# Causal attention on one core: value products in runs of two rounds, sixteen exponential buffers, other tiles placed one by one

**Profiler page.** How to read it: one execution, slowest core, us unless ns; L and a number is a source line. 1 busy time by engine, 2 the same in 40 slices (tenths; PEclk the granted TensorE clock), 3 DMA queues, 4 the chain that set the end, 5 groups by cost and what they waited for, 6 DMA issues and landing times. The chain is left out here.

```text
span 6529.1 us, 101602 instructions
## 1 busy us (share of the span) xinstructions
PE 5865.2 (90%) x29700; PEld 2741.1 (42%) x29700; DVE 4215.3 (65%) x6934; ACT 2697.6 (41%) x5424; POOL 1252.0 (19%) x681
## 2 busy tenths in 40 slices
PE   7699999999997886999999999979897989678889
PEld 3223333333333552233333333336554555466655
DVE  5688787877862236887878878622345632798832
ACT  1046666666673221566666666732221111000011
POOL 1598700000000112000000000001131100577710
PEclk9789999999998997899999999989998999777799
DMA  6412200000002123000000000021101110000011
GB/s 182 123 57 79 67 19 30 17 30 21 27 4 89 55 83 122 23 23 29 18 30 17 30 24 24 4 82 50 48 10 54 39 47 29 27 20 19 20 37 32
DMA packets 216345, 283.99 MB, mean 43 GB/s; under 512 B 17186, under 2 KB 188196, under 8 KB 207140
## 3 DMA queue, kind: packets, MB, share of 16 engines
q1 hardware_dynamic: 198180, 246.14, 12.1%
q0 software_dynamic: 4064, 25.18, 1.1%
q10 hardware_dynamic: 13600, 6.56, 0.3%
HBM read 183.19 MB, written 94.11 MB: 42 GB/s over the span
## 5 line engine op out<-in xcount | busy, mean ns | idle before, releaser
L351 DVE TENSOR_REDUCE a_piece_max<-a_first_ps 128x1 f32<-128x512 f32 (+3 forms) x4608 | 2676.2, 640 | 643.5 <-PE a_first_ps L244 397.5
L323 ACT ACTIVATE a_exps<-a_second_ps 128x512 f32<-128x512 f32 (+3 forms) x4608 | 2243.0, 566 | 1306.1 <-PE a_second_ps L257 809.1
L241 PE MATMUL a_first_ps<-a_k_rows,a_q_rows 96*128 96x512 bf16 (+3 forms) x4608 | 1730.7, 379 | 129.9 <-DMA a_v_cols<-v_cols 98.3
L257 PE MATMUL a_second_ps<-a_q_rows,a_k_rows 98*128 98x512 bf16 (+3 forms) x4608 | 1557.6, 365 | 41.1 <-ACT a_exps L323 27.5
L270 PE MATMUL a_acc_ps<-a_exps,a_v_cols 128*32 128x512 f32 (+3 forms) x9216 | 1213.6, 572 | 0.0
L241 PEld LDWEIGHTS a_first_ps<-a_k_rows,a_q_rows 96*128 96x128 bf16 x4608 | 449.7, 98 | 1410.7 <-DVE a_piece_max L351 1060.4
L257 PEld LDWEIGHTS a_second_ps<-a_q_rows,a_k_rows 98*128 98x128 bf16 x4608 | 444.5, 98 | 589.0 <-ACT a_exps L323 332.0
L888 POOL MEMSET m_spread<- 16x256 f32 x2 | 0.6, 302 | 3038.0 <-POOLq L1960 3038.0
L1034 PE MATMUL f_up_ps<-f_xt,f_wi 128*128 128x512 f32 x896 | 406.7, 597 | 9.8 <-DMA f_bias_out<-in_L_ffn_down_bias_dram 9.8
L1045 PE MATMUL f_y_ps<-f_wd,f_act_t 128*128 128x256 f32 x1792 | 392.1, 379 | 0.0
L1045 PEld LDWEIGHTS f_y_ps<-f_wd,f_act_t 128*128 128x128 f32 x1792 | 338.3, 190 | 46.5 <-issue 1.9
(11 more groups left out here) (216 smaller groups left out, 5322.0 us busy)
## 6 DMA issues: line engine op xcount, KB each, us to landing
v_cols<-p_v_tiles SPq DMA_DIRECT2D x16, 1024.0 KB, 7.1
a_v_cols<-v_cols SPq DMA_DIRECT2D x32, 512.0 KB
f_raw<-x SPq DMA_DIRECT2D x32, 512.0 KB, 4.5
q_parts<-p_parts SPq DMA_DIRECT2D x32, 384.0 KB, 2.7
k_parts<-p_parts SPq DMA_DIRECT2D x32, 384.0 KB, 2.8
a_q_rows<-q_parts SPq DMA_DIRECT2D x32, 384.0 KB
a_k_rows<-k_parts SPq DMA_DIRECT2D x32, 384.0 KB
x<-f_y SPq DMA_DIRECT2D x24, 512.0 KB, 3.2
```

Source lines behind the costliest of these rows:

```text
L241: done = pe.matmul(first_ps[:, j % FS, 0:width], q_rows[0:ROWS, h.slot, qt * P:(qt + 1) * P], k_rows[0:ROWS, h.slot, k0:k0 + width], start ...
L257: done = pe.matmul(second_ps[:, slot, start:BANK], k_rows[0:ROWS + 2, h.slot, kt * P:(kt + 1) * P], q_rows[0:ROWS + 2, h.slot, q0 + start: ...
L323: nc.scalar.activation(exps[:, t % NE, start:BANK], second_ps[:, t % NS, start:BANK], ACT.Exp, scale=HD ** -0.5).then_inc(exp_ready, 1)
L351: nc.vector.reduce_max(piece_max[:, qt, piece:piece + 1], first_ps[:, j % FS, 0:width], AX.X).then_inc(first_read, 1)
```

**Timings so far.**

| what | value |
|---|---|
| median of 3 runs | 6530.19 us (6528.11 to 6543.3) |
| span of the profiled execution | 6529.1 us |
| TensorE (PE) busy | 5865.2 us (90%) |
| VectorE (DVE) busy | 4215.3 us (65%) |
| ScalarE (ACT) busy | 2697.6 us (41%) |
| maxima of first-pass tiles, DVE line 351 | 4608 instructions, 2676.2 us |
| exponentials, ACT line 323 | 4608 instructions, 2243.0 us |
| value products, PE line 270 | 9216 instructions (two for a product), 1213.6 us |

**Computes.**

```python
Q, K, V = (to_heads(Q), to_heads(K), to_heads(V))      # B=1, H=16, S=4096, d_k=16
scores = jnp.einsum('bhqd,bhkd->bhqk', Q, K) / jnp.sqrt(jnp.float32(d_k))
causal = jnp.tril(jnp.ones((S, S), dtype=bool))
scores = jnp.where(causal, scores, -jnp.inf)
attn = jax.nn.softmax(scores, axis=-1)
out = jnp.einsum('bhqk,bhkd->bhqd', attn, V)
...
x = x + _L0_attn_a_ref(_layernorm(x, axis=-1), L0_attn_a_W_qkv, L0_attn_a_W_o)
...
x = x + _L0_attn_b_ref(_layernorm(x, axis=-1), L0_attn_b_W_Q, L0_attn_b_W_K, L0_attn_b_W_V, L0_attn_b_W_O)
```

**Change tried.** Runs of eight value products, and where the jobs stand.

The loop over rounds steps by two: eight score tiles are made, and ahead of the third of them the value products of both rounds stand in one run of eight. The buffers of exponentials are sixteen. Jobs are no longer counted by round but by tile, so that each score tile is followed by the jobs due by then, and none stands between the value products and the next score tile. All jobs are due at 0.86 of the tiles, and the maxima are turned right behind the last job. The scores that run ahead into the next head are eight tiles. The three PSUM buffers of each pass stay.

```diff
-    job_end = [sum(w <= work[-1] * min(1.0, (g + 1) / R / 0.88) for w in work) for g in range(R)]
-    FS, NS, NE = 3, 3, 8
+
+    job_end = [sum(w <= work[-1] * min(1.0, (i + 1) / T / 0.86) for w in work) for i in range(T)]
+    FS, NS, NE = 3, 3, 16
...
-                for t in range(4):
+                for t in range(8):
                     scores(h, t)
 
-            def job_if_due(h, j, due):
-
-                if due:
-                    first_job(h, j)
-                return j + due
-
             def step(h, last):
+
 
                 n, j = h.next(1), len(jobs) + 1 if last else 0
                 if not last:
                     pe.wait_ge(loaded[n.slot], n.filled(LOADED))
-                for g in range(R):
-                    if j == len(jobs):
-                        turn_maxima(n)
-                        j += 1
-                    if g + 1 == R and not last:
+                for g in range(0, R, 2):
+                    ends = g + 2 == R
+                    if ends and not last:
                         pe.wait_ge(shift_stored, n.past(2 * DMA, 2 * DMA))
-                    m, t0 = (h, 4 * g + 4) if g + 1 < R else (n, 0)
-                    for i in range(4):
-                        j = job_if_due(n, j, j < job_end[g])
+                    m, t0 = (n, 0) if ends else (h, 4 * g + 8)
+                    for i in range(8):
                         if i == 2:
                             times_v(h, g)
-                            j = job_if_due(n, j, j < job_end[g])
-                        if g + 1 < R or not last:
+                            times_v(h, g + 1)
+                        if not (ends and last):
                             scores(m, t0 + i)
-                    while j < job_end[g]:
-                        j = job_if_due(n, j, True)
+                        while j < len(jobs) and j < job_end[4 * g + i]:
+                            first_job(n, j)
+                            j += 1
+                        if j == len(jobs):
+                            turn_maxima(n)
+                            j += 1
```

**Estimate beforehand.** VectorE, starved at long runs, was to set the pace: 83.6 + 15.5 plus about 12 us is 111 us a head against some 103, +240 us over thirty heads, to 6770; predicted 6765 us, range 6610 to 6880.

**After the run.** Run time went up by 4.6%.

The changed kernel takes 6835.51 us (median of 4 runs, 6828.01 to 6853.6) against 6535.2 us of the kernel before measured beside it: 1.0461 times as long, 95% interval 1.0443 to 1.0479. The change costs 300 us.

What follows compares the result with a forecast made beforehand.

Steps and rivals of the forecast that it cites:

- The saving: Value products on TensorE: one entry and exit less in two rounds, 0.2 us a pair, 115 us over 18 pairs and 32 heads.
- The gap at VectorE: Across a long run the next job waits 0.30 + 1.87 + 0.22 = 2.4 us; VectorE idles about 1.0 us a pair.
- 1.45 us of work left: At a run of value products, VectorE's three buffers leave it at most about 1.9 - 0.45 = 1.45 us of work.
- today's gap: Before the change, the next job starts 1.30 us after the last one, against VectorE's 1.45 us of work left.
- The picture of one long run as the one cause of waiting: Follow-up theory: the long run starves VectorE with its three buffers; runs of four would bring 6530 to 6640 us.
- The head's total: One head with jobs: 83.6 + 15.5 plus about 12 us makes 111 us, against some 103 before.
- The three terms: Per head: VectorE's own work 83.6 us, its idle time in 15.5 pairs 15.5 us, between heads about 12 us.
- The order behind the run: Behind the long run, one score tile of 0.22 us stands ahead of the job, within the 2.4 us wait.
- The turn of the maxima: Between heads, the turn right behind the last job makes TensorE wait 1 to 2 us.

**Why the prediction was right, and where one of its steps missed.**

**The main cause.** The changed kernel took 6835.51 us against 6535.2 us mainly because VectorE, which takes the row maxima, is starved for longer at every run of value products. Jobs are matmul tiles that VectorE must read, and it has three buffers of them. From the last job ahead of a run to the first one behind it passed 1.30 us in a round before; after the change it is 2.40 us in most runs and 2.46 us in the one looked at closely, where VectorE stood idle for 1.14 us. In one head's part with jobs its idle time grew from 10.3 to 19.5 us and that part from 94.13 to 100.93 us, 6.80 us of the 8.86 us that a head lost. The proof is the kernel with each maximum taken over half of the tile only: the changed kernel then took 6436 us and the one before 6448 us, so with half of VectorE's work out of the way the loss of 300 us is gone, while ScalarE's work and all matmuls were unchanged. That is a net result: the halved changed kernel still loses some time between two heads' jobs and at the turns of the loop, and the long runs' saving covers it.

**Three steps lengthen the head, and their sizes are measured.** Each was undone alone in the changed kernel, whose ordinary head takes 111.46 us against 102.60 us before. Runs cut back to four value products took 6755 us and 109.27 us a head: 2.19 us. The job instead of a score tile first behind the long run took 6763 us and 109.20 us a head: 2.26 us. The turn of the maxima four tiles later took 6790 us and 109.90 us a head: 1.56 us. All three undone took 6635 us and 105.32 us a head, which is 6.14 us less, close to their sum of 6.01 us. The last 2.72 us a head belong to what stayed in (jobs counted by tile, their earlier end, eight tiles of scores ahead, sixteen buffers of exponentials) and are not divided. So the order and the place of jobs and turn cost more than the length of the run does on balance.

**The saving was sized right.** The prediction gave 0.2 us a pair of rounds for one entry and exit less, 115 us in all. Two rounds in one run take 1.86 us to the next matmul's start, against 2 x 1.00 us, and one entry of 0.08 us falls away: 0.22 us. Over the whole span the value products are busy for 1094.5 us against 1213.6 us, 119 us less. The Trainium skill, page TensorEngine Tiling (Array Packing), section Key Properties, says that a change of the tiling mode, not just of the tile, drains TensorE; by that rule fewer changes between the four-column products and the full-width matmuls should save time, and the trace agrees, with 34.2 us of value products in a head's part with jobs before and 30.8 us after:

```profile
L270 PE MATMUL a_acc_ps<-a_exps,a_v_cols 128*32 128x512 f32 (+2 forms) x256 | 34.2, 585 | 0.0
```

```profile
L271 PE MATMUL a_acc_ps<-a_exps,a_v_cols 128*32 128x512 f32 (+2 forms) x256 | 30.8, 578 | 0.0
```

Cutting the runs back to four in the changed kernel gave up 3.7 us of this (37.06 us of value products in a whole head against 33.34), and a head was still 2.19 us shorter. So I estimate the cost of the length alone, ahead of its saving, at 5.9 us a head.

**The gap at VectorE was sized nearly right.** The prediction gave 2.4 us from job to job, and that is what most runs show. It gave 1.0 us idle in a pair of rounds; measured were 1.14 us in the run looked at and 1.22 us in the mean (19.49 us over the 16 runs in a head's part with jobs), about 4 us more a head than the 15.5 us predicted.

**One step missed: that VectorE has 1.45 us of work left, and that today's gap costs it nothing.** The prediction set 1.30 us against 1.45 us of work and so no idle time at a run of four. Yet before the change VectorE idled 10.3 us in a head's part with jobs, 0.33 us for each of 31 runs. In the round that the prediction read it idled 0.20 us, so only 1.30 - 0.20 = 1.10 us of work were left there, and in the long run looked at 2.46 - 1.14 = 1.32 us. Whether the buffers were not all full or the next tile came later than assumed, no run shows. The picture of one long run as the one cause of waiting was wrong too: with runs cut back to four in the changed kernel, which by that picture should have taken 6530 to 6640 us, it took 6755 us.

**The head's total was in part luck.** A head was predicted at 111 us against 103 us, and was 111.46 against 102.60 us. The three terms missed in ways that cancel. VectorE's work in the part with jobs was 81.4 us and not 83.6, its idle time there 19.5 us and not 15.5, and the stretch between two heads' jobs 10.5 us and not 12. And of the 19.5 us, 10.3 were there before the change.

**The order behind the run** was in the prediction as 0.22 us of the gap, for the score tile that the changed kernel issues ahead of the job. That order alone, put into the kernel before, made it 68 us slower (6602 us, 104.88 us a head), 2.28 us a head, as much as it costs behind the long runs.

**The turn of the maxima** was predicted to make TensorE wait 1 to 2 us at each head. It waited 1.28 us, and with the turn four tiles later the stretch between two heads' jobs fell from 10.53 to 8.96 us and the time by 45 us.

**Why the forecast was 70 us low.** It had 8 us a head for 30 heads. The heads away from the turn of the loop lost 8.86 us, which is 26 us more in all. The sum over the 30 heads grew by 291 us, so another 25 us lie beyond the ordinary head, 18 of them in the 8 heads where the loop turns, which the prediction left out. The rest of the 70 us are a base of 6530 for 6535 us, the rounding from 6770 to 6765 us, and some 9 us outside these heads. At one such turn TensorE stopped once before, for 3.08 us; after, it waits 2.16 us for an exponential of the next head and then stops for 3.29 us. The pieces at the lower granted clock (1.2 GHz) add up to 111 us over the 30 heads against 65 us. The halved changed kernel has them too (113 us against 61), and so has the one with run length, order and turn undone (115 us), while the kernel before with the order alone changed has 64 us. So this part of the loss comes neither from VectorE's load nor from those three steps; which of the others brings it was not tried and stays open. With it stays open how the last 100 us of the kernel with all three undone (6635 us) divide.

**What it was not.** ScalarE idles up to 2.46 us in the long run looked at, but it doesn't set the pace in the part with jobs: the kernel got faster when its next tile was put later, and its work was untouched where the loss vanished. No run had ScalarE's own work cut. TensorE's granted clock was 1.00 in the ordinary heads compared, so the clock bears on the turns of the loop and not on the 8.86 us. The Trainium skill, page Perfetto Trace Analysis, section Optimization Strategy, takes a gap that keeps repeating on the engine that should be saturated as a possible sign of too few buffers in SBUF or PSUM. The trace has such a repeating gap at VectorE, 1.14 us in the run looked at, and the three buffers of jobs stayed three. Whether a fourth would close it no run shows: the kernel keeps three for jobs, three for scores and two for sums in PSUM, and no other division was tried.

**What to carry to other kernels.**

When an engine's work is gathered into longer runs, compare the time from the last tile ahead of the run to the first behind it with what the reader's buffers hold, and take that work from the trace, as the time between those two tiles less the reader's idle time, not from the number of buffers. One matmul of order cost as much here (2.26 us a head) as the run's length on balance (2.19 us): the tile for the engine with the least slack goes first behind the run. A halved load on the suspected engine is a direct test of who sets the pace. And when an edit moves work across the border between two stretches, compare them whole.

**What the runs showed that was not expected.**

A score matmul of up to 512 columns, about 0.22 us, issued ahead of the job instead of behind it in each round, cost 68 us in a kernel whose TensorE was 99.9% busy in that stretch (94.07 of 94.13 us) before it was moved. An engine that looks packed can be held so closely by a second one that a change of order without any added work shows up at once; after it, TensorE was busy for 96.05 of 96.57 us, so most of the added time doesn't appear as idle time of TensorE at all. The lengths of its matmuls in that stretch add up to 258 us before and 259 us after, so they overlapped less. Busy time of overlapping matmuls is not the time that they need.
